# Softplus left in PSUM, u on VectorE and VectorE pairs in halves, in a two-layer Mamba block on eight cores

## Chip, cores and metric

One Trainium2 chip, eight cores. The batch of 16 images is split over them, two images for each core; no core talks to another. The metric is the device time in microseconds (us) of the slowest core: 2201.38 us, the median of 3 runs (2198.46 to 2209.26). The engines are named PE (TensorE), DVE (VectorE), ACT (ScalarE), POOL (GpSimd) and SP (SyncE, which here only issues DMAs). A core's 16 DMA engines are shared by all its transfers.

## What is computed

Each image x is 64 x 64 positions of 256 channels. Layer 0 adds a gate from a softmax over the positions; layer 1 is a Mamba block over sequences of T = 64 steps, and nearly all of the time goes there. Cut to what matters (J = 64 sequences of an image, 512 inner channels d, 16 states s):

```
x = x + gate(gn(x)) * gn(x)                     # layer 0
g = gn(x); xc, z = split(g @ W_in.T)            # layer 1
xc = silu(causal_conv4(xc) + conv_b)
dt_in, B, C = split(xc @ W_xproj.T)             # 16, 16, 16
dt = softplus(dt_in @ W_dt.T + b_dt)            # [t, d]
dA = exp(dt[t, d] * A[d, s])                    # A = -exp(A_log)
dBu = (dt * xc)[t, d] * B[t, s]                 # u = dt * xc
h_t = dA_t * h_(t-1) + dBu_t                    # one recurrence for each d, s
y = sum over s of h[t, d, s] * C[t, s]
y = (y + xc * D) * silu(z);  out = rmsnorm(y @ W_out.T) * ln_w + g
```

## The kernel before

Everything is float32. Channels lie on the 128 partitions, tokens along the free axis. The 4096 tokens of an image are cut into 8 groups of 512 tokens (8 sequences of 64 steps), and a group's 512 inner channels are 4 blocks of 128 partitions. One **step** of the kernel is the recurrence of one group. It has 32 **pairs** w = 0 to 31: pair w takes one state s = w mod 16 and two blocks at once (blocks 0 and 1 in the first half of the step, 2 and 3 in the second), so its tiles are 128 x 1024. A core runs 2 images x 8 steps = 16 steps. For each pair

- ACT writes the two decays dA = exp(dt * A) into PSUM, 512 columns each (L1227). It may start when the pair two before has let go of the PSUM slot (`hbank`, two slots).
- POOL multiplies u by the row of B into `drive` (L1326; three buffers, so POOL may be three pairs ahead of DVE's scans).
- DVE runs the recurrence over 1024 columns with one scan instruction (L1530).
- The product of the states by C is made by DVE (L1538) for 22 pairs of a step, and by POOL (L1315) for the 10 pairs of `POOL_PAIRS`. POOL makes the product of pair w in its turn for pair w + 2, behind that pair's drive. For a POOL pair the scan writes its states to SBUF instead of PSUM.
- PE adds the product to y in PSUM, 8 matrix products of 128 columns for each pair (L860). The sum of a POOL pair is queued behind that of the DVE pair after it (`sums`).

The rows of B and C are spread over the partitions by DMAs on SP's queue, 4 buffers each. The dt of the sequences' first steps is set to a huge number so that the decay there is 0 and the next sequence starts afresh (`end_joints`, the joints).

While step n scans group n, the same engines prepare group n + 1 (projection, convolution, z, x_proj, dt) and finish group n - 1 (gate, output product, norm, residual). There is no scheduler: tables at the head of the file say at which half pair v (v = 2w or 2w + 1) of a step each piece is issued, for each engine alone, and every engine goes through its list in order. `SOFTPLUS_ACT = (56, 62)`: ACT makes the softplus of the next group's blocks 0 and 1 at pair 28 and of 2 and 3 at pair 31 (L1152), each time with a load of the softplus table ahead and of the exp table behind. `U_POOL = (60, 60, 14, 26)`: POOL makes u of blocks 0 and 1 at pair 30, of blocks 2 and 3 at pairs 7 and 13 of the next step (L1293), each with its joints (L1299). `GATE_DVE`: DVE multiplies y by silu(z), block by block, at pairs 16 and 0 (L1497). `OUT_DVE` = (5, 10, 15, 21): DVE scales one output tile between a pair's scan and its product (L1480) and adds the residual behind it (L1486). `RT_ACT`: ACT makes the two halves of the residual (L1164) at pairs 29 and 30.

A gate at pair 16 waits until the sums of all 16 pairs before it are in PSUM. An image's first step has no output work (no group before it); its last step has no projection work, and in the first image's last step the layer-0 work of the second image runs beside it (turns, statistics, loads of x).

## Time and profile before

| what | us |
|---|---|
| median of 3 runs | 2201.38 (2198.46 to 2209.26) |
| the profiled execution | 2193.86 |
| its span on the profiled core | 2192.1 (the eight cores: 2179.1 to 2192.1) |
| DVE busy | 2004.3 (91%) |
| POOL busy | 1689.3 (77%) |
| ACT busy | 1482.3 (68%) |
| PE busy | 1436.5 (66%) |
| granted TensorE clock, mean of the core | 0.867 |

The span is from the first to the last instruction of the slowest core; the time of the same execution is 1.8 us longer. The busy shares are means over unlike stages: layer 0 (until 270 us and again from 1126 to 1333 us) hardly uses POOL, and the 16 steps use DVE and POOL almost without a gap, so a stretch of 105 us is the unit to look at. A DVE instruction's duration in the rows reaches about 0.09 us into the next one, so the time that one takes from the engine is the distance between two starts, called the pitch here.

### The profile page before, as it was taken

The page shows a single profiled execution, that of the slowest core. Times are in us where ns is not written, and L with a number is a line of the kernel's source. Part 1 is how long each engine was busy: PE and PEld are TensorE (multiplying, and loading weights), DVE is VectorE, ACT ScalarE, POOL GpSimd, SP SyncE. Part 2 cuts the span into 40 slices and gives each one's busy share as a digit, 9 for nine tenths or more (in the row PEclk, how much of TensorE's full clock was granted, in tenths as well). Part 3 has the DMA queues.
Part 4 walks back from the last instruction along what each step waited for, and adds up shares of the span by engine and source line. Part 5 has one row for each costly group of instructions (what it writes and reads, how often), then busy time and mean ns, then how long its engine had stood idle before and what let it go on. Part 6 is the DMA issues. An engine that isn't in the chain of part 4 may idle for free.

```text
span 2192.1 us, 21609 instructions; the slowest of 8 cores (2179.1 to 2192.1 us)
## 1 busy us (share of the span) xinstructions
PE 1436.5 (66%) x7092; PEld 979.2 (45%) x7092; DVE 2004.3 (91%) x1381; ACT 1482.3 (68%) x2179; POOL 1689.3 (77%) x836
## 2 busy tenths in 40 slices
PE   5000677878787878786660037778878787878755
PEld 2000345555455555555540024555545455555544
DVE  3799599999999999999889977999999999999997
ACT  3797357676767676767769926676776767676743
POOL 0000499999999999999830037999999999999995
PEclk9555899999999999998885569999999999999978
DMA  6100155555555554558840004455656555556553
GB/s 148 47 0 0 33 170 165 154 167 166 178 155 168 168 174 156 166 164 194 189 126 10 0 0 145 157 164 156 176 160 167 163 178 163 166 168 162 171 163 92
DMA packets 171161, 298.45 MB, mean 136 GB/s; under 512 B 20248, under 2 KB 38168, under 8 KB 170024
## 3 DMA queue, kind: packets, MB, share of 16 engines
q1 hardware_dynamic: 171048, 297.07, 46.8%
q8 instruction: 56, 0.92, 0.2%
q14 instruction: 57, 0.47, 0.1%
HBM read 287.46 MB, written 9.54 MB: 135 GB/s over the span
## 4 chain that ended last, share of the span: by engine, by line
DVE 38%; POOL 21%; issue 20%; ACT 10%; DMA 5%; PE 5%; SPq 1%; DVEq 0%; POOLq 0%; ACTq 0%
DVE psum L1530 21%; POOL drive L1326 12%; DVE prod L1530 7%; ACT arena L1068 6%; POOL prod L1315 6%; DVE arena L1408 6%; DMA arena<-bc_rows 2%; DVE prod L1538 2%; POOL xT L1343 2%; DMA bc_rows<-arena 1%; PE psum L616 1%; POOL arena L1293 1%; ACT psum L1227 1%; DVE arena L1497 1%; ACT arena L1080 1%
## 5 line engine op out<-in xcount | busy, mean ns | idle before, releaser
L1326 POOL TENSOR_TENSOR drive<-arena 128x1024 f32<-128x1024 f32 x512 | 1196.5, 2363 | 24.3 <-DMA arena<-bc_rows 19.7
L1227 ACT ACTIVATE psum<-arena,amat 128x512 f32<-128x512 f32 x1024 | 665.0, 682 | 413.2 <-DVE prod L1538 338.9
L1530 DVE TENSOR_TENSOR_SCAN psum<-psum,drive 128x1024 f32<-128x1024 f32 x352 | 803.9, 2284 | 46.1 <-POOL drive L1326 42.1
L860 PE MATMUL psum<-ident,prod 128*128 128x128 f32 x4096 | 584.5, 298 | 322.0 <-DVE prod L1538 315.9
L860 PEld LDWEIGHTS psum<-ident,prod 128*128 128x128 f32 x4096 | 503.1, 154 | 499.7 <-DVE prod L1538 477.7
L1538 DVE TENSOR_TENSOR prod<-psum,arena 128x1024 f32<-128x1024 f32 x352 | 430.5, 1223 | 39.7 <-DMA arena<-bc_rows 3.0
L1315 POOL TENSOR_TENSOR prod<-prod,arena 128x1024 f32<-128x1024 f32 x160 | 376.8, 2355 | 22.1 <-DVE prod L1530 21.4
L1530 DVE TENSOR_TENSOR_SCAN prod<-psum,drive 128x1024 f32<-128x1024 f32 x160 | 364.9, 2281 | 1.7 <-POOL drive L1326 0.8
L1343 POOL TENSOR_TENSOR xT<-xT,arena 128x512 f32<-128x512 f32 x32 | 39.3, 1267 | 376.9 <-DVE arena L1443 376.9
L1408 DVE CUSTOM_DVE_ANT_0 arena<-arena 128x4096 f32<-128x4096 f32 x64 | 280.8, 4422 | 14.5 <-ACT arena L1068 13.0
L1068 ACT ACTIVATE arena<-arena,nm,x1c 128x4096 f32<-128x4096 f32 x64 | 242.7, 3792 | 12.0 <-DVE num L1408 11.9
L647 PE MATMUL psum<-ident,gt 128*128 128x128 f32 x128 | 20.3, 331 | 295.8 <-DVE gt L1437 293.9
L754 PE MATMUL psum<-raw,cdiag 128*128 128x512 f32 x448 | 209.1, 593 | 1.5 <-ACT raw L1135 1.5
L647 PEld LDWEIGHTS psum<-ident,gt 128*128 128x128 f32 x128 | 19.4, 242 | 296.7 <-issue 152.8
L1293 POOL TENSOR_TENSOR arena<-arena 128x512 f32<-128x512 f32 x64 | 81.0, 1277 | 53.5 <-ACT arena L1152 53.5
L782 PE MATMUL psum<-win,arena 128*128 128x512 f32 x224 | 107.5, 603 | 2.6 <-DVE osb L1486 2.6
L808 PE MATMUL psum<-wout,arena 128*128 128x256 f32 x448 | 108.0, 385 | 0.0
L746 PE MATMUL psum<-arena,win 128*128 128x512 f32 x224 | 105.4, 593 | 0.0
L754 PEld LDWEIGHTS psum<-raw,cdiag 128*128 128x128 f32 x448 | 77.2, 190 | 62.8 <-issue 60.9
L808 PEld LDWEIGHTS psum<-wout,arena 128*128 128x128 f32 x448 | 84.3, 194 | 20.8 <-issue 11.5
L926 ACT ACT_TABLE_LOAD x61 | 78.3, 1283 | 7.0 <-DVE w3r L1563 5.9
L853 PEld LDWEIGHTS psum<-ddiag,arena 128*128 128x128 f32 x512 | 76.9, 235 | 13.6 <-issue 6.7
(147 smaller groups left out, 1374.4 us busy)
## 6 DMA issues: line engine op xcount, KB each, us to landing
arena<-bc_rows SPq DMA_DIRECT2D x1024, 256.0 KB, 4.1
arena<-x SPq DMA_DIRECT2D x32, 256.0 KB, 9.4
arena<-x_rows SPq DMA_DIRECT2D x8, 1024.0 KB, 6.9
out<-osb SPq DMA_DIRECT2D x32, 256.0 KB, 4.2
win<-win_t SPq DMA_DIRECT2D x1, 1024.0 KB, 12.2
bc_rows<-arena SPq DMA_DIRECT2D x16, 64.0 KB, 3.4
wout<-wout_t SPq DMA_DIRECT2D x1, 512.0 KB, 4.5
wx<-wxp SPq DMA_DIRECT2D x1, 256.0 KB, 8.7
```

Source lines behind the costliest of these rows:

```text
L746: mm = nc.tensor.matmul(pbank[:, 0, :], win[:, h, i * P:(i + 1) * P], g2[:, h, :], start=(h == 0), stop=(h == CC - 1))
L754: mm = nc.tensor.matmul(seq(pbank[:, 0, :]), cdiag[:, i, tap, :], raw[:, i, :, tap:tap + T], start=(tap == 0), stop=(tap == TAPS - 1))
L782: mm = nc.tensor.matmul(pbank[:, 1, :], g2[:, h, i * P:(i + 1) * P], win[:, h, DI:2 * DI], start=(h == 0), stop=(h == CC - 1))
L808: nc.tensor.matmul(bank[:, 0:C], yg[:, yg_slot(q, k), i * P:(i + 1) * P], wout[:, k, :], start=(k == 0), stop=(k == DK - 1))
L860: last = nc.tensor.matmul(ybank[:, kk, m * P:(m + 1) * P], prod[:, w % SLOTS, kk, m * P:(m + 1) * P], ident[:], start=False, stop=(w % NS ...
L1068: nc.scalar.activation(ee[:, i % 2, :], x0b, ACT.Exp, bias=nm[:, 2, i:i + 1], scale=x1c[:, i:i + 1], accum_out=den[:, i:i + 1]).then_inc(s ...
L1227: nc.scalar.activation(hbank[:, w % 2, kk, :], dt_sb[:, q, k, :], ACT.Exp, scale=amat[:, k, s:s + 1]).then_inc(s_da, 1)
L1315: nc.gpsimd.tensor_tensor(pair, pair, c_sb[:, w % 4:w % 4 + 1, :].to_broadcast([P, 2, GT]), ALU.mult).then_inc(s_pp, 1)
L1326: nc.gpsimd.tensor_tensor(drive[:, (n * PAIRS + w) % DRIVES, :, :], u_sb[:, q, 2 * half:2 * half + 2, :], b_sb[:, w % 4:w % 4 + 1, :].to_b ...
L1408: nc.vector.tensor_tensor_reduce(out=ee[:, i % 2, :], in0=ee[:, i % 2, :], in1=x2b, scale=1.0, scalar=0.0, op0=ALU.mult, op1=ALU.add, accu ...
L1530: nc.vector.tensor_tensor_scan(wide(state), wide(decay), wide(drive[:, (n * PAIRS + w) % DRIVES, :, :]), 0.0, ALU.mult, ALU.add).then_inc( ...
L1538: nc.vector.tensor_tensor(prod[:, w % SLOTS, :, :], decay, c_sb[:, w % 4:w % 4 + 1, :].to_broadcast([P, 2, GT]), ALU.mult).then_inc(s_pr, 1)
```

## The change

Five edits, which hang together.

1. Softplus (ACT) writes dt back into the PSUM bank that it read (`softplus`), and no longer to SBUF. A new instruction of ACT, `copy_dt`, copies it to SBUF later: blocks 0 and 1 at v = 58 (pair 29), blocks 2 and 3 at v = 64, which is pair 0 of the next step (`DT_ACT`). In an image's first group the four copies stand behind the four softplus.
2. u is made by DVE from that PSUM bank (`make_u` now in the vector block), two blocks between the scan and the product of pair 28 and two at pair 31 (`U_DVE`). POOL makes no u any more. The banks are free for PE only when both the copy and u are done, so PE waits for `s_u` wherever it waited for `s_dt`.
3. POOL sets the joints of two blocks with one instruction, at v = 60 (pair 30) and v = 68 (pair 2 of the next step) (`JOINTS_POOL`).
4. POOL gets an eleventh product by C: pair 13 is replaced by pairs 12 and 14 in `POOL_PAIRS`. DVE has 21 left.
5. A DVE pair with nothing between its scan and its product (`something_between`) runs in halves (`pair_in_halves`): scan of 512 columns, scan of 512, product of 512, product of 512, and the first scan waits only for the first decay.

Beside them the first half of the residual moves on ACT from pair 29 to pair 23 (`RT_ACT`).

```diff
@@ -69,16 +69,18 @@
 XC_ACT = (8, 18, 28, 38)
 CONV_ACT = (14, 24, 34)
 NORM_ACT = (2, 2)
-RT_ACT = (58, 60)
+RT_ACT = (46, 60)
 ZSILU_ACT = 12
 SILU_ACT = 44
 Z_ACT = (16, 26, 36, 48)
 XD_ACT = 52
 SOFTPLUS_ACT = (56, 62)
+DT_ACT = (58, 64)
+U_DVE = (28, 31)
 OUT_ACT = (10, 20, 30, 40)
 OUT_DVE = (5, 10, 15, 21)
 GATE_DVE = (16, 16, 0, 0)
-U_POOL = (60, 60, 14, 26)
+JOINTS_POOL = (60, 68)
 YG_ACT = (35, 35, 3, 3)
 
 
@@ -107,7 +109,7 @@
 
 
 
-POOL_PAIRS = (1, 4, 7, 10, 13, 17, 20, 23, 26, 29)
+POOL_PAIRS = (1, 4, 7, 10, 12, 14, 17, 20, 23, 26, 29)
 NP = len(POOL_PAIRS)
 ND = PAIRS - NP
 
...
@@ -585,6 +589,7 @@
                         pe.wait_ge(s_xtd, b * (NG * CC) + (q - 1))
                     elif b:
                         pe.wait_ge(s_dt, n * DK)
+                        pe.wait_ge(s_u, n * DK)
                         pe.wait_ge(s_zd, n * DK)
                         if q == 1:
                             pe.wait_ge(s_od, (n - 2) * GTILES + (1 + OUT_CREDIT))
...
@@ -1106,8 +1117,11 @@
                 nc.scalar.activation(xd, psum[:, 0, :], ACT.Copy).then_inc(s_xdd, 1)
                 for i in range(DK):
                     softplus(n, q, i, psum[:, 1 + i, :])
+                for i in range(DK):
+                    copy_dt(n, q, i, psum[:, 1 + i, :])
                 exp_ln_table()
                 act.wait_ge(s_dt, n * DK + DK)
+                act.wait_ge(s_u, n * DK + DK)
 
             def first_z(n, q):
 
@@ -1145,11 +1159,23 @@
                     for i in (2 * half, 2 * half + 1):
                         softplus(n, q, i, pbank[:, i % 2, :])
                     exp_ln_table()
+                copy_dts(v, n, q)
 
             def softplus(n, q, i, bank):
 
                 act.wait_ge(s_dtf, n * DK + (i + 1))
-                nc.scalar.activation(dt_sb[:, q, i, :], bank, ACT.Softplus, bias=bdt[:, i:i + 1]).then_inc(s_dt, 1)
+                nc.scalar.activation(bank, bank, ACT.Softplus, bias=bdt[:, i:i + 1]).then_inc(s_sp, 1)
+
+            def copy_dt(n, q, i, bank):
+
+                act.wait_ge(s_u, n * DK + (i + 1))
+                nc.scalar.activation(dt_sb[:, q, i, :], bank, ACT.Copy).then_inc(s_dt, 1)
+
+            def copy_dts(v, n, q):
+
+                for half in steps(DT_ACT, v):
+                    for i in (2 * half, 2 * half + 1):
+                        copy_dt(n, q, i, pbank[:, i % 2, :])
 
             def span(g):
                 return slice(g * GT, (g + 1) * GT)
@@ -1241,6 +1267,7 @@
                                 normalise(h, n + 1, g + 1)
                             project(v, n + 1, 1 - q, first)
                         if outp:
+                            copy_dts(v + 2 * PAIRS, n, q)
                             output(v, n - 1, proj)
                         if v == (ZSILU_ACT if proj else LAST_ZSILU_ACT):
                             z_silu(n, q)
@@ -1287,25 +1314,17 @@
 
         @block.gpsimd
         def _(pool):
-            def make_u(n, q, i):
-
-                pool.wait_ge(s_dt, n * DK + (i + 1))
-                nc.gpsimd.tensor_tensor(u_sb[:, q, i, :], dt_sb[:, q, i, :], xc_sb[:, q, i, :],
-                                        ALU.mult).then_inc(s_u, 1)
-
-            def end_joints(n, q, i):
-
-                pool.wait_ge(s_u, n * DK + (i + 1))
-                nc.gpsimd.tensor_tensor(seq(dt_sb[:, q, i, :])[:, :, 0:1], half_big[:], half_big[:],
-                                        ALU.add).then_inc(s_dtz, 1)
-
-            def project(v, n, q, blocks):
-
-                there = [i for i in steps(U_POOL, v) if i in blocks]
-                for i in there:
-                    make_u(n, q, i)
-                for i in there:
-                    end_joints(n, q, i)
+            def end_joints(n, q, half):
+
+                pool.wait_ge(s_dt, n * DK + (2 * half + 2))
+                first = dt_sb[:, q, 2 * half:2 * half + 2, :].rearrange("p k (j t) -> p k j t", t=T)[:, :, :, 0:1]
+                nc.gpsimd.tensor_tensor(first, half_big[:].to_broadcast([P, 2, GJ, 1]), half_big[:].to_broadcast([P, 2, GJ, 1]), ALU.add).then_inc(s_dtz, 2)
+
+            def project(v, n, q, halves):
+
+                for half in steps(JOINTS_POOL, v):
+                    if half in halves:
+                        end_joints(n, q, half)
 
             def multiply_by_c(n, w):
 
@@ -1330,9 +1349,9 @@
                         multiply_by_c(n, w - 2)
                     for v in (2 * w, 2 * w + 1):
                         if late:
-                            project(v, n, q, (2, 3))
+                            project(v + 2 * PAIRS, n, q, (1,))
                         if proj:
-                            project(v, n + 1, 1 - q, (0, 1))
+                            project(v, n + 1, 1 - q, (0,))
 
             for b in range(NB):
                 n0 = b * NG
@@ -1342,10 +1361,7 @@
                         pool.wait_ge(s_gx, b * (NG * CC) + (CC * c + h + 1))
                         nc.gpsimd.tensor_tensor(xT[:, h, c * GT:(c + 1) * GT], xT[:, h, c * GT:(c + 1) * GT],
                                                 gT[:, h, c * GT:(c + 1) * GT], ALU.add).then_inc(s_r1, 1)
-                for i in range(2):
-                    make_u(n0, 0, i)
-                for i in range(2):
-                    end_joints(n0, 0, i)
+                end_joints(n0, 0, 0)
                 step(n0, 0, True, True)
                 for p in range(NG // 2 - 1):
                     n = n0 + 2 * p
@@ -1472,6 +1488,11 @@
                     nc.vector.scalar_tensor_tensor(out=acc, in0=raw[:, i, :, tap:tap + T], scalar=cw[:, i, tap:tap + 1],
                                                    in1=acc, op0=ALU.mult, op1=ALU.add).then_inc(s_cvv, 1)
 
+            def make_u(n, q, i, bank):
+
+                dve.wait_ge(s_sp, n * DK + (i + 1))
+                nc.vector.tensor_tensor(u_sb[:, q, i, :], xc_sb[:, q, i, :], bank, ALU.mult).then_inc(s_u, 1)
+
             def scale_output(i, n, bank):
 
                 dve.wait_ge(s_sq, n * (3 * GTILES) + (3 * i + 3))
@@ -1497,6 +1518,8 @@
                 nc.vector.tensor_tensor(z, ybank[:, kk, :].rearrange("p (m e) -> p m e", m=GTILES), z,
                                         ALU.mult).then_inc(s_gy, 1)
 
+            first_halves = [0]
+
             def step(n, q, prev, proj, following):
 
 
@@ -1511,6 +1534,10 @@
                     if prev:
                         for i in steps(OUT_DVE if proj else LAST_OUT_DVE, w):
                             scale_output(i, n - 1, pbank[:, 1, :])
+                    if proj:
+                        for half in steps(U_DVE, w):
+                            for i in (2 * half, 2 * half + 1):
+                                make_u(n + 1, 1 - q, i, pbank[:, i % 2, :])
 
                 def after(w):
 
@@ -1518,8 +1545,38 @@
                         for i in steps(OUT_DVE if proj else LAST_OUT_DVE, w):
                             add_residual(i, n - 1, pbank[:, 1, :])
 
+                def something_between(w):
+
+                    return bool(steps(GATE_DVE, w) or (proj and steps(U_DVE, w)) or (prev and steps(OUT_DVE if proj else LAST_OUT_DVE, w)))
+
+                def pair_in_halves(w):
+
+
+                    slot = hbank[:, w % 2, :, :]
+                    for kk in range(2):
+                        dve.wait_ge(s_da, n * UNITS + (2 * w + kk + 1))
+                        if kk == 0:
+                            dve.wait_ge(s_db, n * PAIRS + (w + 1 + DRIVE_CREDIT))
+                        nc.vector.tensor_tensor_scan(slot[:, kk, :], slot[:, kk, :],
+                                                     drive[:, (n * PAIRS + w) % DRIVES, kk, :], 0.0, ALU.mult,
+                                                     ALU.add).then_inc(s_h if kk else s_ha, 1)
+                    first_halves[0] += 1
+                    row_there(dve, s_c, n, w)
+                    dve.wait_ge(s_sum, n * PAIRS + (summed_through(w - SLOTS) + SUM_CREDIT))
+                    dve.wait_ge(s_ha, first_halves[0])
+                    nc.vector.tensor_tensor(prod[:, w % SLOTS, 0, :], slot[:, 0, :], c_sb[:, w % 4, :], ALU.mult)
+                    dve.wait_ge(s_h, n * PAIRS + (w + 1 + H_CREDIT))
+                    nc.vector.tensor_tensor(prod[:, w % SLOTS, 1, :], slot[:, 1, :], c_sb[:, w % 4, :],
+                                            ALU.mult).then_inc(s_pr, 1)
+
                 for w in range(PAIRS):
                     half, s = divmod(w, NS)
+
+                    if not by_pool(w) and not something_between(w):
+                        pair_in_halves(w)
+                        if following is not None:
+                            ahead(w, following)
+                        continue
 
                     dve.wait_ge(s_da, n * UNITS + (2 * w + 2))
                     dve.wait_ge(s_db, n * PAIRS + (w + 1 + DRIVE_CREDIT))
@@ -1590,6 +1647,8 @@
                 layer0(b)
                 for j, i in enumerate(FIRST_DVE):
                     convolve(n0, j, i)
+                for i in range(DK):
+                    make_u(n0, 0, i, psum[:, 1 + i, :])
                 step(n0, 0, False, True, None)
                 for p in range(NG // 2 - 1):
                     n = n0 + 2 * p
```

**DVE, pairs 11 to 14 of a step inside an image.** `psum<-psum,drive` is a scan whose states stay in PSUM, `prod<-psum,drive` the scan of a POOL pair, `prod<-psum,arena` the product by C. Before (L1530 scan, L1538 product):

```order
L1530 SCALAR_TENSOR_TENSOR psum<-psum,drive 128x1024
L1538 TENSOR_TENSOR prod<-psum,arena 128x1024
L1530 SCALAR_TENSOR_TENSOR psum<-psum,drive 128x1024
L1538 TENSOR_TENSOR prod<-psum,arena 128x1024
L1530 SCALAR_TENSOR_TENSOR prod<-psum,drive 128x1024
L1530 SCALAR_TENSOR_TENSOR psum<-psum,drive 128x1024
L1538 TENSOR_TENSOR prod<-psum,arena 128x1024
```

And after the change (L1560 and L1587 scans, L1567 and L1569 half products):

```order
L1560 SCALAR_TENSOR_TENSOR psum<-psum,drive 128x512 x2
L1567 TENSOR_TENSOR prod<-psum,arena 128x512
L1569 TENSOR_TENSOR prod<-psum,arena 128x512
L1587 SCALAR_TENSOR_TENSOR prod<-psum,drive 128x1024
L1560 SCALAR_TENSOR_TENSOR psum<-psum,drive 128x512 x2
L1567 TENSOR_TENSOR prod<-psum,arena 128x512
L1569 TENSOR_TENSOR prod<-psum,arena 128x512
L1587 SCALAR_TENSOR_TENSOR prod<-psum,drive 128x1024
```

Pairs 11 and 13 are halved, and between the scans of 12, 13 and 14 there is now one product (of 13) where there were two (of 12 and 14).

**DVE, pairs 28 to 31 and the first scan of the next step.** Before:

```order
L1530 SCALAR_TENSOR_TENSOR psum<-psum,drive 128x1024
L1538 TENSOR_TENSOR prod<-psum,arena 128x1024
L1530 SCALAR_TENSOR_TENSOR prod<-psum,drive 128x1024
L1530 SCALAR_TENSOR_TENSOR psum<-psum,drive 128x1024
L1538 TENSOR_TENSOR prod<-psum,arena 128x1024
L1530 SCALAR_TENSOR_TENSOR psum<-psum,drive 128x1024
L1538 TENSOR_TENSOR prod<-psum,arena 128x1024
L1530 SCALAR_TENSOR_TENSOR psum<-psum,drive 128x1024
```

After; L1494 (`arena<-arena,psum`) is u from xc and the bank with dt:

```order
L1494 TENSOR_TENSOR arena<-arena,psum 128x512 x2
L1595 TENSOR_TENSOR prod<-psum,arena 128x1024
L1587 SCALAR_TENSOR_TENSOR prod<-psum,drive 128x1024
L1560 SCALAR_TENSOR_TENSOR psum<-psum,drive 128x512 x2
L1567 TENSOR_TENSOR prod<-psum,arena 128x512
L1569 TENSOR_TENSOR prod<-psum,arena 128x512
L1587 SCALAR_TENSOR_TENSOR psum<-psum,drive 128x1024
L1494 TENSOR_TENSOR arena<-arena,psum 128x512 x2
L1595 TENSOR_TENSOR prod<-psum,arena 128x1024
L1587 SCALAR_TENSOR_TENSOR psum<-psum,drive 128x1024
```

Two u stand behind the scan of pair 28 and two behind that of pair 31, each pair of them ahead of the product; pair 30 is halved.

**ACT, from the decays of pair 29 to those of pair 1 of the next step.** `psum<-arena,amat` x2 are the two decays of a pair. Before (L1152 softplus, L1164 residual):

```order
L1227 ACTIVATE psum<-arena,amat 128x512 x2
L1164 ACTIVATE arena<-xT,gn,rp 128x512
L1227 ACTIVATE psum<-arena,amat 128x512 x2
L1164 ACTIVATE arena<-xT,gn,rp 128x512
L1227 ACTIVATE psum<-arena,amat 128x512 x2
L1152 ACT_TABLE_LOAD
L1152 ACTIVATE arena<-psum,bdt 128x512 x2
L926 ACT_TABLE_LOAD
L1227 ACTIVATE psum<-arena,amat 128x512 x4
```

After (L1167 softplus in place, L1172 the copies, L1190 residual):

```order
L1253 ACTIVATE psum<-arena,amat 128x512 x2
L1172 ACTIVATE arena<-psum 128x512 x2
L1253 ACTIVATE psum<-arena,amat 128x512 x2
L1190 ACTIVATE arena<-xT,gn,rp 128x512
L1253 ACTIVATE psum<-arena,amat 128x512 x2
L1167 ACT_TABLE_LOAD
L1167 ACTIVATE psum<-psum,bdt 128x512 x2
L937 ACT_TABLE_LOAD
L1253 ACTIVATE psum<-arena,amat 128x512 x2
L1172 ACTIVATE arena<-psum 128x512 x2
L1253 ACTIVATE psum<-arena,amat 128x512 x2
```

Two copies stand behind the decays of pair 29 and two behind those of pair 0; one of the two residuals is gone from here.

## Rows read from the trace of the kernel before

**Rows 1.** Who waited for whom, 380 to 1000 us: total, times, longest

```profile
POOL prod L1315 <- DVE prod L1530: 8.9, 12, 1.1
...
DVE psum L1530 <- POOL drive L1326: 2.6, 5, 0.5
```

**Rows 2.** Timeline of DVE at a step's start: start, duration, line, tiles, count

```profile
1647.55 2.30 DVE L1530 TENSOR_TENSOR_SCAN psum<-psum,drive 128x1024 f32<-128x1024 f32 x1 [0.52 <-POOL drive L1326]
1649.76 1.27 DVE L1497 TENSOR_TENSOR arena<-psum,arena 128x512 f32<-128x512 f32 x2
1650.94 1.22 DVE L1538 TENSOR_TENSOR prod<-psum,arena 128x1024 f32<-128x1024 f32 x1
1652.08 2.28 DVE L1530 TENSOR_TENSOR_SCAN prod<-psum,drive 128x1024 f32<-128x1024 f32 x1
1654.27 2.27 DVE L1530 TENSOR_TENSOR_SCAN psum<-psum,drive 128x1024 f32<-128x1024 f32 x1
1656.68 1.23 DVE L1538 TENSOR_TENSOR prod<-psum,arena 128x1024 f32<-128x1024 f32 x1
1657.82 2.29 DVE L1530 TENSOR_TENSOR_SCAN psum<-psum,drive 128x1024 f32<-128x1024 f32 x1
```

**Rows 3.** Timeline of DVE, a pair with output work, and the next step's first scan

```profile
1663.58 2.27 DVE L1530 TENSOR_TENSOR_SCAN psum<-psum,drive 128x1024 f32<-128x1024 f32 x1
...
1667.60 2.29 DVE L1530 TENSOR_TENSOR_SCAN psum<-psum,drive 128x1024 f32<-128x1024 f32 x1
...
1752.50 2.30 DVE L1530 TENSOR_TENSOR_SCAN psum<-psum,drive 128x1024 f32<-128x1024 f32 x1 [0.50 <-POOL drive L1326]
```

**Rows 4.** Timeline of POOL, the end of a step

```profile
1742.66 2.50 POOL L1293 TENSOR_TENSOR arena<-arena 128x512 f32<-128x512 f32 x2
1745.12 0.36 POOL L1299 TENSOR_TENSOR arena<-half_big 128x8 f32<-128x8 f32 x2
1745.43 2.34 POOL L1326 TENSOR_TENSOR drive<-arena 128x1024 f32<-128x1024 f32 x1
1747.73 2.35 POOL L1315 TENSOR_TENSOR prod<-prod,arena 128x1024 f32<-128x1024 f32 x1
1750.04 9.41 POOL L1326 TENSOR_TENSOR drive<-arena 128x1024 f32<-128x1024 f32 x4
```

**Rows 5.** Timeline of ACT, around pair 22 and across the step's end

```profile
1722.62 1.30 ACT L1227 ACTIVATE psum<-arena,amat 128x512 f32<-128x512 f32 x2
...
1750.12 1.30 ACT L1227 ACTIVATE psum<-arena,amat 128x512 f32<-128x512 f32 x2
```

**Rows 6.** Timeline of DVE, the scan of pair 23

```profile
1724.00 2.28 DVE L1530 TENSOR_TENSOR_SCAN prod<-psum,drive 128x1024 f32<-128x1024 f32 x1
```

**Rows 7.** Timeline of PE, the sum of pair 15

```profile
1700.21 1.09 PE L860 MATMUL psum<-ident,prod 128*128 128x128 f32 x8 [1.74 <-DVE prod L1538]
```

**Rows 8.** Timeline of ACT in the first group

```profile
267.73 2.52 ACT L1227 ACTIVATE psum<-arena,amat 128x512 f32<-128x512 f32 x4
270.20 1.54 ACT L1116 ACTIVATE arena<-psum 128x512 f32<-128x512 f32 x3
```

**Rows 9.** Timeline of DVE, the first scan of the first image

```profile
271.62 2.30 DVE L1530 TENSOR_TENSOR_SCAN psum<-psum,drive 128x1024 f32<-128x1024 f32 x1 [14.28 <-POOL drive L1326]
```

**Rows 10.** Timeline of DVE, the second image's first two steps and its last

```profile
1333.67 2.30 DVE L1530 TENSOR_TENSOR_SCAN psum<-psum,drive 128x1024 f32<-128x1024 f32 x1 [13.46 <-POOL drive L1326]
...
1437.56 2.30 DVE L1530 TENSOR_TENSOR_SCAN psum<-psum,drive 128x1024 f32<-128x1024 f32 x1 [0.51 <-POOL drive L1326]
...
2067.55 2.30 DVE L1530 TENSOR_TENSOR_SCAN psum<-psum,drive 128x1024 f32<-128x1024 f32 x1 [0.51 <-POOL drive L1326]
...
2113.76 2.30 DVE L1530 TENSOR_TENSOR_SCAN psum<-psum,drive 128x1024 f32<-128x1024 f32 x1 [1.26 <-POOL drive L1326]
...
2172.26 1.23 DVE L1538 TENSOR_TENSOR prod<-psum,arena 128x1024 f32<-128x1024 f32 x1
```

**Rows 11.** Who waited for whom, DVE, 1005.4 to 1125 us (first image's last step)

```profile
DVE psum L1530 <- ACT psum L1227: 3.9, 4, 1.8
```

10 lines of the change are left out of this document (9 added, 1 removed).

## The prediction

> **What bounds the kernel now.** The table of busy times says DVE 91%, but it averages over layer 0 and the steps, so I went next to the timelines of one step. A steady step lasts from one first scan to the next: 1752.50 - 1647.55 = 104.95 us [rows 2, 3]. In it DVE waits once, 0.50 to 0.52 us at pair 0, for a drive of POOL [rows 1 to 3]. So DVE's own work is 104.45 us a step. The same step on POOL: its waits come to 8.9 us in 12 places from 380 to 1000 us, 5.9 steps [rows 1], 1.5 us a step, so its work is 103.4 us. Two engines are full at once, and neither can be shortened alone: POOL would hold DVE if DVE lost more than about 1 us. ACT waits for DVE in these steps and PE for DVE; both have room on the mean, but ACT is just in time in one place: the decays of pair 23 start at 1722.62 and last 1.30, and DVE's scan of that pair starts at 1724.00, 0.08 us behind their end [rows 5, 6].
>
> **DVE's prices, as pitches.** From rows 2: a DVE pair is 1657.82 - 1654.27 = 3.55 (scan to product 2.41, product to scan 1.14); a POOL pair is 1654.27 - 1652.08 = 2.19; the pair with two gates is 1652.08 - 1647.55 = 4.53, so two 512-column products of one PSUM and one SBUF tensor between scan and product cost 0.98. The scan-to-product pitch of 2.41 against 2.19 scan-to-scan shows a stall of 0.22: the product waits for the scan's end (1654.27 + 2.27) and starts 0.14 later, where unheld instructions overlap by 0.08. Two gates take 1.18, so a 512-column product is 0.59 against 1.14 for 1024 columns, which leaves 2 x 0.59 - 1.14 = 0.04 that each instruction pays whatever its length.
>
> **The change part by part, on DVE, steady step.**
> - One pair goes to POOL: 3.55 - 2.19 = 1.36 less.
> - Four u products, two at a time between a scan and its product, the gates' form: 2 x 0.98 = 1.96 more.
> - Pairs in halves: 21 DVE pairs less 7 with something between (0, 5, 15, 16, 21, 28, 31) are 14. No row has a scan of 512 columns. Bounds: if the whole pitch scales, 1.10; if it had the slope of a product (1.14 - 0.59 = 0.55 for 512 columns) only, 2.19 - 0.55 = 1.64. I take the product's fixed 0.04: (2.19 - 0.04)/2 + 0.04 = 1.115, since a scan takes twice a product's pitch at the same width, so its columns, and not its start, must make up the time. The halved pair is 2 x 1.115 + 2 x 0.59 = 3.41: the stall of 0.22 is covered (the first product needs a scan that ended 1.1 us ago, the second has the first product between), two more instructions cost 0.08. That is 0.14 less for each, 2.0 us for 14. Between the bounds the pair is 3.38 to 4.46.
> - Sum: 104.45 - 1.36 + 1.96 - 2.0 = 103.05.
>
> **On POOL.** Four u go: two take 2.46 from start to start, so 4.9 a step; the joints (two 0.31) become two instructions in place of four, 0.3 less; one product more, 2.31 [rows 4]. 103.4 - 4.9 - 0.3 + 2.3 = 100.5, now 2.5 us below DVE. The wait of 0.50 at pair 0 came from the two u ahead of drive 31; it goes. What is late next is at pairs 10 to 16, where POOL has three products close together. Let POOL be as far ahead as it may: its product of 7 starts when scan 7 has ended, and then come drives 10, 11, 12, product 10, drives 13, 14, product 12, drives 15, 16, product 14, at 2.31 to 2.33 each. Drive 15 is ready 21.1 us after the end of scan 7; DVE, with 3.41 for a halved pair, 2.19 for a POOL pair and 2.9 for pair 10 (2.19, the output work's 0.47 [rows 2, 3] and 0.22 that it can't hide there), wants it about 0.2 us earlier. Product 14 ends after 25.7 us. PE adds pair 14 only then (0.93 from start to start of 8 matmuls, 1.09 to their end [rows 7]), and the gate at pair 16 needs it: PE ends at 26.9 to 27.1 and DVE's gate is due at about 27.2. So 0 to 0.2 there. I count 0.15.
>
> **On ACT.** Four copies of 0.51 (three z copies take 1.54 [rows 8]) are 2.0 more a step; in place in PSUM I take softplus at its old price (decays write PSUM in 0.65 each, so 0.1 either way is the bound). At the step's end I walked the list: softplus of blocks 0 and 1 ends about 1.6 us ahead of their u (behind scan 28), the copies end before product 28 does, PE's dt products for blocks 2 and 3 start behind the sum of pair 28 and are there when softplus asks; softplus 2 and 3 ends about 1.6 us before their u. The exp table and the decays of pair 0 then end about 1.3 us before scan 0; before the change they ended 1752.50 - 1751.42 = 1.1 ahead [rows 3, 5]. The copies of blocks 2 and 3 stand between the decays of pairs 0 and 1, which wait for product 31 anyway. The copy's wait for u, the only added wait on ACT, has the decays of pair 30 (then of pair 1) queued behind it; those wait for a DVE product later than u, so nothing is lost. PE's added waits for u end before those for the copy. At pair 22 the silu chain of ACT is fixed and DVE arrives 0.14 sooner: 0.1 of waiting there. The residual moved to pair 23 (0.8) delays the decays of pair 24 to about 0.2 us before their scan: free, but with little cover. Without the move it would stand in the chain at the step's end.
>
> Steady step: 103.05 + 0.15 + 0.1 = 103.3, 1.65 less than 104.95; 12 such steps are 19.8.
>
> **First steps (2).** 1437.56 - 1333.67 = 103.89 before [rows 10], of which DVE works some 101.2: no output work (three pairs at 4.02 - 3.55 = 0.47, pair 10 at about 0.8) and no gates at pair 0 (0.98) [rows 2, 3]. After: -1.36 + 1.96 - 17 x 0.14 = 99.5; DVE is now ahead of POOL's drive 15 by 1.0 and of ACT behind the silu of z (pair 6) by 0.4, gate 0.2: 101.1. Gain 2.8, twice 5.6. In front of it DVE stood idle 14.28 us [rows 9], so the four u there are free; the four copies and the table put the first decays from 267.73 to about 269.8 and their end to 271.1, and the first scan waits for the drive until 271.62 all the same [rows 8, 9]. If the drive came earlier the copies would cost up to 2.
>
> **Last steps.** Second image: 2067.55 to 2173.4 (2172.26 + 1.14), 105.85, with waits of 1.26 and more for drives behind late u products [rows 10]. Work 104.3 - 1.36 - 14 x 0.14 = 101.0, plus 1.1 for drive 15: gain 3.7. First image: DVE waits for ACT, rows of C and POOL in turn [rows 11], and layer 0 of the next image follows behind PE, ACT and DMAs; I take 2 of a possible 0 to 4.
>
> Sum 19.8 + 5.6 + 3.7 + 2 = 31 us of the profiled execution's 2193.9 (span 2192.1): 2163. The median shown, 2201.4, lies 7.5 above that execution; the steps are the same there, so I take the 31 off it: 2170.
>
> **A rule against it.** Rows 2 give 0.04 us for one more instruction in a row of unheld ones, and a stall of 0.22 for a product that waits for its scan. The Trainium skill, page "VectorE: DVE Perf Modes", section "Rules for kernel authors", says to minimize the number of VectorE operations and not the semaphores, and its section on the TRN2 errata gives a PSUM-source instruction a fixed 120 cycles (0.125 us). By that, an estimate from the page, two more instructions cost 0.25 and save nothing but the stall, and halving would lose 0.03 a pair: 0.17 more than I take, 38 us over the steps, 2208. The trace disagrees on the stall, which it shows as real, and on the fixed part for products; for a scan no row here shows it.
>
> **Rivals.**
> 1. *The halves cost what they save, or more.* Place: each halved pair. Rows 2 have durations too: a product is 1.22 for 1024 and 0.635 (1.27 for two) or more for 512, so a fixed part of up to 0.13 could be charged whole to each added instruction if back-to-back halves don't overlap. Then the pair is 3.55 - 0.22 + 2 x 0.13 = 3.59 in place of 3.41, 0.18 x 14 = 2.5 a step, 16 steps 41: 2170 + 41 = 2211, slower. It decides from 31/(16 x 28) = 0.07 us above my 0.04 for each added instruction; half way, 2190 to 2201, is no change. For it: no row has a short scan. Against: the gates' 0.59 and the output work's 0.47 for two instructions of 256 columns show no such price.
> 2. *POOL's three products hold DVE.* Place: drive 15 and the gate at 16. If POOL arrives at product 7 a little late or the rows of C do, each step pays about 1 us more: 16 us, 2186. For it: my walk left 0.1 to 0.3 us. Against: POOL has 2.5 us to spare over the step.
> 3. *ACT becomes the bound.* Place: pairs 22 to 24 and the step's end. Half a microsecond a step would be 8 us: 2178. For it: 0.08 us of room at pair 23 [rows 5, 6]. Against: the first half scan needs only the first decay.
>
> **Chances.** Forecast 2170 (2162 to 2179): 0.54, with rival 3 as its upper part another 0.08; rival 2, 0.16; rival 1, slower 0.08 and even 0.10; a greater gain than forecast (scan pitch 1.10 and fewer waits, about 2158) 0.04. A measurement of this kernel tells 0.5%, 11 us, from no change, so faster means below 2190: 0.54 + 0.08 + 0.16 + 0.04 less 0.02 of rival 2's far end = 0.80; within 0.12; slower 0.08. The range, 2158 to 2197, leaves out rival 1's slower end and little more.
>
> **What would show it.** Right: halved scans of about 1.20 us duration and 1.12 pitch, half products at 0.59; first scans 103.3 us apart; no wait for POOL at pair 0; POOL idle 3 us a step. Wrong: a gap between the half scans; waits of DVE for drive 15, for PE at the gates of pair 16, or for ACT at pairs 23, 24 or 0; a drive or product of POOL longer than 2.36.

## The result

| | us |
|---|---|
| before, median of 4 runs | 2199.92 (2194.48 to 2209.26) |
| after, median of 4 runs | 2174.91 (2172.97 to 2175.38) |
| ratio after to before, 95% interval | 0.9886 (0.9856 to 0.9915) |
| the profiled execution after | 2175.38 |
| its span | 2173.6 (the eight cores: 2162.0 to 2173.6) |

Some executions of a kernel come in a slower state, with a lower granted clock on one die; the medians from here on are those of the fast runs alone, and where a ratio and a median differ (by 0.3% at most) some of these were slightly disturbed too.

The change saves 25 us, 1.1%. Forecast was 2170, inside a range of 2158 to 2197; 31 us were expected to go. From one profiled execution to the other it is 2193.86 - 2175.38 = 18.5 us, where the working gave 31, so the two traces leave 12.5 us to be explained. (These are the slowest core of each; on the mean of the eight cores the spans fall from 2187.5 to 2166.7, by 20.8 us.) The head of the page of the changed kernel:

```profile
PE 1441.6 (66%) x7092; PEld 996.1 (46%) x7092; DVE 2023.1 (93%) x1893; ACT 1511.1 (70%) x2243; POOL 1642.9 (76%) x756
...
L1560 DVE TENSOR_TENSOR_SCAN psum<-psum,drive 128x512 f32<-128x512 f32 x464 | 540.9, 1212 | 10.2 <-POOL drive L1345 6.9
```

DVE is busy 18.8 us longer than before though the kernel is shorter: in this sum each instruction reaches 0.08 to 0.09 into the next one, and there are more of them, so busy time is no measure of work here. The pitches are. The timeline of DVE in a steady step (start, duration, line, tiles, count), with halved pairs, the two u behind scan 28, and the first scan of the next step:

```profile
486.13 2.32 DVE L1560 TENSOR_TENSOR_SCAN psum<-psum,drive 128x512 f32<-128x512 f32 x2
488.36 0.67 DVE L1567 TENSOR_TENSOR prod<-psum,arena 128x512 f32<-128x512 f32 x1
488.95 0.68 DVE L1569 TENSOR_TENSOR prod<-psum,arena 128x512 f32<-128x512 f32 x1
489.55 2.33 DVE L1560 TENSOR_TENSOR_SCAN psum<-psum,drive 128x512 f32<-128x512 f32 x2
...
568.03 2.29 DVE L1587 TENSOR_TENSOR_SCAN psum<-psum,drive 128x1024 f32<-128x1024 f32 x1
570.23 1.26 DVE L1494 TENSOR_TENSOR arena<-arena,psum 128x512 f32<-128x512 f32 x2
571.41 1.22 DVE L1595 TENSOR_TENSOR prod<-psum,arena 128x1024 f32<-128x1024 f32 x1
572.54 2.28 DVE L1587 TENSOR_TENSOR_SCAN prod<-psum,drive 128x1024 f32<-128x1024 f32 x1
...
582.66 2.29 DVE L1587 TENSOR_TENSOR_SCAN psum<-psum,drive 128x1024 f32<-128x1024 f32 x1
```

A halved pair is 489.55 - 486.13 = 3.42, against 3.55 whole in [rows 2]: the two half scans take 2.23, the products 0.59 and 0.60, and the 0.22 between a scan and its product is gone. The pair with two u is 572.54 - 568.03 = 4.51, like the gates' 4.53. The step that begins at 479.43 is 103.23 long, without a wait that the rows show; the mean of the twelve steady steps is 103.55, against 104.99 before. The waits in the stretch of [rows 1], now (total, times, longest):

```profile
POOL prod L1334 <- DVE prod L1587: 9.9, 10, 2.1
POOL drive L1345 <- DMA arena<-bc_rows: 7.5, 5, 2.4
DVE psum L1560 <- ACT psum L1253: 0.8, 2, 0.4
POOL drive L1345 <- DVE psum L1587: 0.6, 1, 0.6
POOL arena L1321 <- ACT arena L1172: 0.6, 2, 0.3
DVE arena L1518 <- PE psum L871: 0.4, 2, 0.2
```

DVE's wait for a drive at pair 0 is gone; POOL idles 18.6 us in 5.9 steps, 3.1 a step (7.5 of the 18.6 are waits for rows of B). What is new is small here: gates that wait for PE. In the first step it is large. DVE's timeline, first step of the first image (only what waited):

```profile
271.40 2.30 DVE L1587 TENSOR_TENSOR_SCAN psum<-psum,drive 128x1024 f32<-128x1024 f32 x1 [3.90 <-ACT psum L1253]
...
293.51 2.29 DVE L1587 TENSOR_TENSOR_SCAN prod<-psum,drive 128x1024 f32<-128x1024 f32 x1 [0.37 <-ACT psum L1253]
...
310.72 2.35 DVE L1560 TENSOR_TENSOR_SCAN psum<-psum,drive 128x512 f32<-128x512 f32 x2 [0.27 <-POOL drive L1345]
...
317.65 2.35 DVE L1560 TENSOR_TENSOR_SCAN psum<-psum,drive 128x512 f32<-128x512 f32 x2 [1.21 <-POOL drive L1345]
...
325.01 1.29 DVE L1518 TENSOR_TENSOR arena<-psum,arena 128x512 f32<-128x512 f32 x2 [1.63 <-PE psum L871]
...
330.12 2.35 DVE L1560 TENSOR_TENSOR_SCAN psum<-psum,drive 128x512 f32<-128x512 f32 x2 [0.50 <-ACT psum L1253]
...
346.73 2.29 DVE L1587 TENSOR_TENSOR_SCAN prod<-psum,drive 128x1024 f32<-128x1024 f32 x1 [0.61 <-ACT psum L1253]
```

These six waits are 4.6 us (the first row is the start of the step). The gates of pair 16 (L1518) wait 1.63. PE's timeline and the granted clock (PEclk, the column behind POOL) of the same place say why:

```profile
314.30 2.08 PE L871 MATMUL psum<-ident,prod 128*128 128x128 f32 x16 [1.89 <-DVE prod L1569]
316.21 1.88 PE L763 MATMUL psum<-raw,cdiag 128*128 128x512 f32 x4
321.23 3.67 PE L871 MATMUL psum<-ident,prod 128*128 128x128 f32 x16 [3.13 <-DVE prod L1569]
324.70 3.11 PE L763 MATMUL psum<-raw,cdiag 128*128 128x512 f32 x4
...
318.00:321.20 3.20, 0.10 (x1) 0.00 (x0) 3.20 (x5) 0.00 (x0) 3.20 (x2) 0.87 0.51 193
321.20:325.00 3.80, 3.77 (x17) 3.77 (x18) 2.18 (x1) 1.31 (x2) 3.80 (x3) 0.50 0.42 99
```

PE sums pairs 13 and 12 in 2.08, does a convolution, is idle for 3.13, and then needs 3.67 for the same 16 matmuls for pairs 15 and 14: the clock is 0.50 in that stretch, the 1.2 GHz level. POOL's product of pair 14 does not hold them: PE starts them without a gap when DVE's product of pair 15 is there. In the kernel before the clock was low in the first step too, but only the 8 matmuls of pair 15 stood ahead of the gates, and the gates of pair 16 never waited:

```profile
320.00 3.02 PE L860 MATMUL psum<-ident,prod 128*128 128x128 f32 x16 [3.32 <-DVE prod L1538]
323.57 1.35 PE L860 MATMUL psum<-ident,prod 128*128 128x128 f32 x8 [0.55 <-DVE prod L1538]
```

The steady steps pay for the clock as well, some of them. The 16 matmuls ahead of the gates, in the changed kernel's third and fourth step (103.24 and 104.05 long):

```profile
529.88 1.97 PE L871 MATMUL psum<-ident,prod 128*128 128x128 f32 x16 [2.33 <-DVE prod L1595]
...
633.12 2.53 PE L871 MATMUL psum<-ident,prod 128*128 128x128 f32 x16 [2.32 <-DVE prod L1595]
```

On the eight cores together there are 96 steady steps. In 63 of them the granted clock over these 16 matmuls is 1.00 and the step is 103.27 long on the mean; in the other 33 it is 0.55 to 0.79, the matmuls take 2.41 to 3.49, and the step is 104.07 long, by a late gate and then by pair 18, whose decays come late behind it. In the kernel before, with 8 matmuls behind 1.74 us of idle time, it is 1.00 in all 96.

Where the 18.5 us went, from step start to step start (before minus after): 17.3 in the twelve steady steps; -0.7 and +0.3 in the two first steps; 0.9 and 1.5 in the two last; -0.9 between the images (softmax and layer 0); the rest is under 0.3.

### The profile page after: what moved, and what is told of

It is laid out like the page before. It is cut to its first block, busy times and chain, and to the rows that moved or that the text cites. A ratio compares the mean times of both kernels' runs of the same rounds, so it can differ in the third digit from the quotient of the medians.

```text
span 2173.6 us, 22161 instructions; the slowest of 8 cores (2162.0 to 2173.6 us)
## 1 busy us (share of the span) xinstructions
PE 1441.6 (66%) x7092; PEld 996.1 (46%) x7092; DVE 2023.1 (93%) x1893; ACT 1511.1 (70%) x2243; POOL 1642.9 (76%) x756
## 4 chain that ended last, share of the span: by engine, by line
DVE 38%; issue 23%; POOL 16%; ACT 10%; PE 8%; DMA 3%; SPq 1%; DVEq 0%; POOLq 0%; ACTq 0%
POOL drive L1345 10%; DVE psum L1560 8%; DVE psum L1587 7%; ACT arena L1079 6%; DVE arena L1424 6%; DVE prod L1587 6%; DVE prod L1569 4%; POOL prod L1334 4%; DVE prod L1595 3%; PE psum L871 2%; POOL xT L1362 2%; PE psum L621 1%; DMA arena<-bc_rows 1%; DVE prod L1567 1%; ACT arena L1091 1%
## 5 line engine op out<-in xcount | busy, mean ns | idle before, releaser
L871 PE MATMUL psum<-ident,prod 128*128 128x128 f32 x4096 | 572.9, 295 | 308.4 <-DVE prod L1569 190.6
L1560 DVE TENSOR_TENSOR_SCAN psum<-psum,drive 128x512 f32<-128x512 f32 x464 | 540.9, 1212 | 10.2 <-POOL drive L1345 6.9
L1334 POOL TENSOR_TENSOR prod<-prod,arena 128x1024 f32<-128x1024 f32 x176 | 415.3, 2360 | 34.9 <-DVE prod L1587 32.5
L1587 DVE TENSOR_TENSOR_SCAN prod<-psum,drive 128x1024 f32<-128x1024 f32 x176 | 401.7, 2282 | 4.9 <-ACT psum L1253 3.9
L1587 DVE TENSOR_TENSOR_SCAN psum<-psum,drive 128x1024 f32<-128x1024 f32 x104 | 237.8, 2286 | 11.6 <-ACT psum L1253 11.2
L652 PE MATMUL psum<-ident,gt 128*128 128x128 f32 x128 | 19.8, 325 | 295.3 <-DVE gt L1453 293.1
L763 PE MATMUL psum<-raw,cdiag 128*128 128x512 f32 x448 | 215.4, 608 | 0.0
L1567 DVE TENSOR_TENSOR prod<-psum,arena 128x512 f32<-128x512 f32 x232 | 156.8, 676 | 1.0 <-DMA arena<-bc_rows 1.0
L1569 DVE TENSOR_TENSOR prod<-psum,arena 128x512 f32<-128x512 f32 x232 | 157.6, 680 | 0.0
L652 PEld LDWEIGHTS psum<-ident,gt 128*128 128x128 f32 x128 | 18.8, 236 | 296.2 <-issue 151.8
L1595 DVE TENSOR_TENSOR prod<-psum,arena 128x1024 f32<-128x1024 f32 x104 | 126.7, 1218 | 0.3
```

The costliest lines, as they stand in the source:

```text
L763: mm = nc.tensor.matmul(seq(pbank[:, 0, :]), cdiag[:, i, tap, :], raw[:, i, :, tap:tap + T], start=(tap == 0), stop=(tap == TAPS - 1))
L871: last = nc.tensor.matmul(ybank[:, kk, m * P:(m + 1) * P], prod[:, w % SLOTS, kk, m * P:(m + 1) * P], ident[:], start=False, stop=(w % NS ...
L1334: nc.gpsimd.tensor_tensor(pair, pair, c_sb[:, w % 4:w % 4 + 1, :].to_broadcast([P, 2, GT]), ALU.mult).then_inc(s_pp, 1)
L1560: nc.vector.tensor_tensor_scan(slot[:, kk, :], slot[:, kk, :], drive[:, (n * PAIRS + w) % DRIVES, kk, :], 0.0, ALU.mult, ALU.add).then_inc ...
L1569: nc.vector.tensor_tensor(prod[:, w % SLOTS, 1, :], slot[:, 1, :], c_sb[:, w % 4, :], ALU.mult).then_inc(s_pr, 1)
L1587: nc.vector.tensor_tensor_scan(wide(state), wide(decay), wide(drive[:, (n * PAIRS + w) % DRIVES, :, :]), 0.0, ALU.mult, ALU.add).then_inc( ...
```

## The experiments

The ratios are to the kernel before; the changed kernel is 0.9886. Length of a step is the distance between its first scan and the next step's, on one core.

**1 to 4: each part alone.** The first three take parts out of the changed kernel, the fourth puts one into the kernel before.

```diff
-                    if not by_pool(w) and not something_between(w):
+                    if False:
```

> The changed kernel with every VectorE pair whole again (11 GpSimd products, u on VectorE as changed). My theory: VectorE's own work sets the step, and a halved pair is 0.13 us shorter (3.42 against 3.55), so 14 pairs of a step, 17 of a first one, cost 1.8 to 2.2 us a step: some 28 us over 16 steps, about 2203, level with the kernel before; distance of first scans 105.3 to 105.5. Rival (the gain is u's and the eleventh product's, the halves only move waits about): within 8 us of the changed kernel, 2175 to 2183.

```diff
-POOL_PAIRS = (1, 4, 7, 10, 12, 14, 17, 20, 23, 26, 29)
+POOL_PAIRS = (1, 4, 7, 10, 13, 17, 20, 23, 26, 29)
```

> The changed kernel with the ten GpSimd products of before (13 in place of 12 and 14). VectorE works 3.42 - 2.19 = 1.2 us more a step. Theory A (the eleventh product gave back part of its worth as waits at drive 15 and at the gates of pair 16): steady step 104.2 to 104.7, first steps no longer than with eleven, in all 8 to 14 us above the changed kernel, 2183 to 2189, and the waits of VectorE for PE at the gates of pair 16 fall from 1.4 to 1.6 in the first steps to under 0.3. Theory B (the waits have nothing to do with it): the full 16 x 1.2 = 19.5 us, about 2194, with the gate's waits as they were.

Both edits together:

> The changed kernel with whole pairs and ten GpSimd products: of the change there is left that u is made by VectorE from PSUM and dt copied afterwards. Theory: u costs VectorE 1.96 us a step and frees GpSimd, which nothing then uses; the wait of 0.5 at pair 0 goes: +1.45 a step, 16 steps 23 us above the kernel before, 2215 to 2225, slower. Rival (GpSimd's late u held more than the 0.5 that shows at pair 0): within 0.5% of the kernel before.

The function `pair_in_halves`, its semaphore and its call from the loop over the pairs, put into the kernel before:

> The kernel before with its VectorE pairs in halves and nothing else. Theory: GpSimd is full at 103.4 us of work in a step of 104.95 and becomes the bound; the halves shorten VectorE's work by 0.13 x 16 = 2.1 us but the step only by 0.5 to 1.4, waits of VectorE for drives grow by the rest; 8 to 20 us less than before. Rival (VectorE alone is the bound, GpSimd keeps up): 2.1 us a step, 33 us less, about 2167, faster than the changed kernel.

| kernel | median us | ratio (95%) | steady step, no wait at its gates |
|---|---|---|---|
| whole pairs, 11 products | 2204.16 | 1.0041 (1.0018 to 1.0064) | 104.94 |
| halves, 10 products | 2180.98 | 0.9945 (0.9917 to 0.9974) | 104.35 |
| whole pairs, 10 products | 2209.21 | 1.0053 (1.0037 to 1.0069) | 106.32 |
| before with halves | 2184.55 | 0.9939 (0.9918 to 0.9959) | 104.18, mean |
| as changed | 2174.91 | 0.9886 (0.9856 to 0.9915) | 103.24 |
| before | 2199.92 | 1 | 104.99, mean |

The steady step is a sum. From 104.99, u on DVE costs 106.32 - 104.99 = 1.33 (two pairs at 4.51 - 3.55, less the wait of 0.5 that goes); halving 15 pairs gives 106.32 - 104.35 = 1.97, 0.131 a pair, and with eleven products 104.94 - 103.24 = 1.70 for 14, 0.121 a pair; the eleventh product gives 1.38 with whole pairs (1.36 is a pair's difference), but 1.11 in place of 1.22 with halves, and 0.8 there on the mean of 103.55.

In the medians the halves are worth 29 us, by the ratios 34: experiment 1 met its theory (2203), and its rival fell. Not all of that is DVE's own work. On the eight cores the mean steady step of whole pairs is 105.81, 2.26 above the changed kernel's. Of these 1.70 are the work; the rest is the clock at the gates, which is low in 58 of its 96 steady steps, 1.36 us each, against 33 at 0.80.

Experiment 2 lies 6 us above the changed kernel in the medians (on the mean of the eight traced cores 8.4, by the ratios 13), where theory A had 8 to 14 and theory B 19.5. The steady step is 104.35, as theory A had it, and the first steps are 102.0 on the mean of the eight cores, 1.2 shorter than with eleven products though DVE has more to do in them. The waits of DVE for PE at the gates, over the whole run, for the changed kernel:

```profile
DVE arena L1518 <- PE psum L871: 10.5, 10, 2.1
```

with ten products:

```profile
DVE arena L1518 <- PE psum L871: 3.2, 2, 1.7
```

and for whole pairs with eleven:

```profile
DVE arena L1518 <- PE psum L871: 14.7, 12, 2.0
```

With ten, the only two that are left are the final gates of an image, which waited before too (3.5 in 2). So the eleventh product at 12 and 14 gave back 7 us at the gates, and theory A holds.

Experiment 3 is slower than the kernel before, but by 9 us in the medians and 15 in the profiled executions' spans, where its theory had 23: the 1.33 comes in the twelve steady steps (16 us), and the first steps are 0.2 shorter than before. Its rival (within 0.5% in time) is missed by 0.03, less than the interval can tell; the steady step of 106.32 is what speaks for the theory.

Experiment 4 shows why the parts had to come together. DVE's waits from 440 to 1000 us of core 2:

```profile
DVE psum L1563 <- POOL drive L1327: 6.7, 6, 1.1
DVE psum L1536 <- POOL drive L1327: 2.5, 5, 0.5
```

and POOL's in the same stretch:

```profile
POOL prod L1316 <- DVE prod L1563: 4.1, 11, 0.6
POOL drive L1327 <- DMA arena<-bc_rows: 0.2, 1, 0.2
```

DVE now waits 1.7 us a step for POOL, and POOL only 0.8 for anything: its 103.4 us of work hold the step at 104.2. The halves save DVE 2.1 (17 pairs) and the step 0.8. The theory held; the rival's 2167 fell.

**5, 10, 11: the eleventh product elsewhere.**

```diff
-POOL_PAIRS = (1, 4, 7, 10, 12, 14, 17, 20, 23, 26, 29)
+POOL_PAIRS = (1, 3, 6, 8, 10, 13, 17, 20, 23, 26, 29)
```

> The changed kernel with its eleven GpSimd products at pairs 1, 3, 6, 8, 10, 13 (in place of 1, 4, 7, 10, 12, 14) and 17, 20, 23, 26, 29. Pair 15 is then summed alone in front of the gates, with 8 matmuls, as before the change. Theory A (the shortfall is the wait for the sum of pairs 15 and 14 at the gates of pair 16): waits of VectorE for TensorE at the gates of pair 16 fall from 7 us in eight places to none, steady step 103.2 on average (103.5 now), first steps 1.5 shorter, in all 6 to 10 us below the changed kernel, about 2166. Theory B (eleven products make GpSimd late wherever they stand): the waits move to drives behind pairs 8 and 10, time as the changed kernel's, 2172 to 2178.

```diff
+POOL_PAIRS = (1, 4, 7, 9, 11, 13, 17, 20, 23, 26, 29)
```

> The changed kernel with its eleven products at pairs 1, 4, 7, 9, 11, 13, 17, 20, 23, 26, 29: the pair behind ScalarE's silu of z (7) and the number of products ahead of drive 15 stay as they are, pair 15 is summed alone ahead of the gates, and pair 10, which has the output work behind its scan, is VectorE's, so that work covers the stall of its product. Theory: no gate wait but the last, no wait for ScalarE at pair 7; steady step 103.24 - 0.2 = 103.0 against 103.5 on the mean, first steps 1.5 shorter, in all 8 to 11 us below the changed kernel, 2164 to 2167. Rival (ScalarE, which makes the decays of pairs 8 to 12 beside its own z, conv and output work, becomes late as with products at 3, 6, 8): steady steps of 103.8 to 104.2 with waits for decays, 5 us or more above the changed kernel.

```diff
+POOL_PAIRS = (1, 4, 7, 10, 13, 17, 20, 23, 25, 27, 29)
```

> The changed kernel with six of its eleven products in the second half: pairs 1, 4, 7, 10, 13 as before the change, and 17, 20, 23, 25, 27, 29. Theory: the gates of pair 16 stand as before the change and don't wait; drive 15 and drive 13 in the first steps don't wait either; GpSimd's crowded stretch is 23 to 29, beside pairs 28 and 31 that u makes 1.0 us longer each, so it catches up there; steady step 103.1 to 103.4, in all 6 to 10 us below the changed kernel. Rival (GpSimd's lag at the step's end is handed on to pair 0, as the lag of u was before the change): a wait of VectorE for a drive at pairs 27 to 31 or 0 of 0.5 us or more a step, time as the changed kernel's or up to 8 us above.

All three took the gates' waits away but for the final gates of an image, and none is faster than the changed kernel. Medians and ratios are 2182.69, 0.9918 (0.9888 to 0.9949); 2184.07, 0.9944 (0.9916 to 0.9971); 2177.67, 0.9921 (0.9887 to 0.9954), so 8, 9 and 3 us more in the medians; their steady steps are 104.2, 104.35 and 104.1. The third is too near for the times to tell; on the mean of the eight traced cores it is 3.6 us longer. My theory missed each time. Of the first, theory B was right that waits move to a drive behind 8 and 10 (pair 11's), but more comes from ACT at pair 7, and the time is worse than it said; of the second, the rival's time came, by POOL's drives and not by ACT's decays; of the third, the rival came whole.

The third also isolates the first steps. With eleven products, but five and not six in the first half, they take 101.6 us on the mean of the eight cores, half a microsecond above the 101.1 that was forecast for the changed kernel, which takes 103.2.

DVE's waits in the second image's steady steps (1440 to 2010 us, 5.5 steps), products at 1, 3, 6, 8, 10, 13:

```profile
DVE psum L1560 <- ACT psum L1253: 2.4, 6, 0.5
DVE psum L1560 <- POOL drive L1345: 1.8, 6, 0.3
```

at 1, 4, 7, 9, 11, 13:

```profile
DVE psum L1560 <- POOL drive L1345: 7.4, 6, 1.2
```

and with six in the second half:

```profile
DVE psum L1587 <- POOL drive L1345: 3.2, 5, 0.6
```

A walk with two sums in it, made afterwards, finds POOL's waits: POOL goes drive w, then product w-2, at 2.32 to 2.34 each, and may start drive w only when scan w-3 has ended; DVE goes 2.19 for a POOL pair, 3.42 halved, 3.55 whole, plus what stands between. As an estimate it puts 1.1 to 1.4 in front of the scan of pair 14 for products at 9, 11, 13 (measured 1.22), 0.4 to 0.6 at pair 28 for 25, 27, 29 (measured 0.63), and 0 to 0.3 at pair 15 for the changed kernel (0.1). The prediction had walked the changed placement alone. That placement has some 0.2 us of room, not spare time: pair 10, which the output work makes 3.03 long, lets POOL catch up between 7 and 12. With the first placement there is also ACT: its silu of z, with two table loads of 1.28, stands ahead of the decays of pair 7, and a POOL pair at 6 brings DVE there 1.2 us earlier.

**6 and 9: work for TensorE in its idle stretch.**

```diff
+            def add_zeros(count):
+                for i in range(count):
+                    nc.tensor.matmul(ybank[:, i % 2, 0:P], wdt[64:P, 0:P], ident[64:P, :], start=False, stop=False, skip_group_check=True)
...
+                    if w == NS - 1:
+                        add_zeros(20)
                     if s == NS - 1:
```

> The changed kernel with 20 more matmuls of TensorE in each step, 128 columns wide and with a zero weight tile (they add nothing), in the stretch in which TensorE sits idle ahead of the sums of pairs 15 and 14. Theory A (the 16 matmuls of those sums are late because TensorE's clock fell to half while it was idle): the granted clock of the stretch of the sums in a first step rises from 0.50 to above 0.9, the 16 take 1.9 to 2.1 us in place of 3.67, the gate's wait in the first step goes from 1.63 to 0 to 0.3, all gate waits but the last one together under 2 us, and the time is 4 to 8 us below the changed kernel's. Theory B (the sums are late because GpSimd's product 14 is, or because they stand one behind the other): the waits stay within 0.4 us of what they were, the time too, or it rises since TensorE has more to do.

Ratio 0.9996 (0.9968 to 1.0024): 24 us lost. Theory A had a gain; theory B had left room for a rise, for the reason that came. PE in the first step, core 6, and its clock:

```profile
316.52 1.88 PE L763 MATMUL psum<-raw,cdiag 128*128 128x512 f32 x4
318.34 4.73 PE L880 MATMUL psum<-ident,wdt 64*128 64x128 f32 x40
323.00 1.97 PE L871 MATMUL psum<-ident,prod 128*128 128x128 f32 x16
...
321.20:325.00 3.80, 3.80 (x34) 3.67 (x33) 2.36 (x2) 1.30 (x2) 3.80 (x3) 1.00 0.26 86
```

The clock stays at 1.00 and the sums take 1.97, as theory A said (so too in all 96 steady steps of the eight cores), but each of my matmuls is two in the profile: 40 of 0.118, 4.73 us in a hole of 3.1 (2.3 in a steady step). The sums start 1.7 late and the gates wait 1.5 to 1.9 in nearly every step. Too much was put in; so once more with 8.

> The run with 20 zero matmuls put 40 passes of 0.118 us, 4.73 us, into an idle stretch of 3.1 us (2.3 in a steady step), so they pushed the sums back by what they saved. Here there are 8 of them, 16 passes, 1.9 us, less than the idle time in every step. Theory A (TensorE's clock, fallen while it is idle): the clock stays at 1.00 in the stretch of the sums, the 16 matmuls take 1.97, they start when product 15 is ready, and no gate at pair 16 waits more than 0.3 us outside the last steps; gate waits of the whole run under 4 us in place of 10.5, most of it the final gate's; 3 to 7 us below the changed kernel. Theory B (not the clock): gate waits of 1.4 to 1.6 in the first steps stay.

Median 2172.00, ratio 0.9877 (0.9847 to 0.9908): from the changed kernel's 2174.91 and 0.9886 not to be told apart. The trace says more. In the second image of core 0 none of the six steps that follow the first waits at its gates. On the eight cores together, with PE idle for some 0.35 us ahead of the sums in place of 2.3, the clock over the 16 matmuls is 1.00 in 92 of the 96 steady steps and never at the low level; those 92 are 103.27 long, where the changed kernel's 96 are 103.55. In the first steps the gates of the sixteen cases (eight cores, two images) waited 1.2 us on the mean in the changed kernel and 0.8 here: in 6 of 16 the clock fell all the same, though PE was idle for 1.0 only, as on core 6:

```profile
312.77 2.05 PE L880 MATMUL psum<-ident,wdt 64*128 64x128 f32 x16
315.84 3.56 PE L871 MATMUL psum<-ident,prod 128*128 128x128 f32 x16 [1.02 <-DVE prod L1577]
...
315.80:319.30 3.50, 3.46 (x17) 3.46 (x18) 2.19 (x1) 1.30 (x2) 3.50 (x3) 0.52 0.39 68
```

The four steady steps that are not at 1.00 are the second of the first image on cores 0 to 3, where the eight were too many: PE had a clock of 0.81 there, ran without a gap, and the gates waited 2.0. So the gate waits of the whole run are 7.1 us on core 0 where theory A had under 4, and its 3 to 7 us of gain did not show.

The changed kernel itself holds a clean case. Core 7 in the first step of the second image is idle just as long, and its clock does not fall:

```profile
1364.20 2.10 PE L871 MATMUL psum<-ident,prod 128*128 128x128 f32 x16 [2.09 <-DVE prod L1569]
1366.13 1.88 PE L763 MATMUL psum<-raw,cdiag 128*128 128x512 f32 x4
1371.14 2.08 PE L871 MATMUL psum<-ident,prod 128*128 128x128 f32 x16 [3.12 <-DVE prod L1569]
...
1373.32 1.29 DVE L1518 TENSOR_TENSOR arena<-psum,arena 128x512 f32<-128x512 f32 x2
```

2.08 for the 16, and no wait at the gate. Of the sixteen cases of the changed kernel, fourteen have the 16 matmuls at 3.0 to 3.7 us and a gate wait of 0.97 to 1.63; two have them at 2.08 and no wait. So the wait is the clock's, shown. That it falls because PE has too little to do ahead of the sums is shown for the steady steps, where 33 low cases of 96 became none when work was put into the hole; in the first steps 8 zeros left 6 of 16 low, 20 left none. When it falls stays open: core 7 kept it behind 3.12 us of idle time, and so did 63 steady steps behind 2.3.

**7: the gates one pair later.**

```diff
-GATE_DVE = (16, 16, 0, 0)
+GATE_DVE = (17, 17, 0, 0)
```

> The changed kernel with the gates of blocks 0 and 1 behind the scan of pair 17 in place of pair 16, 3.4 us later. Theory: the sums of pairs 15 and 14 have long ended, no wait for TensorE there; pair 16 comes in halves (3.42) and the gates stand unhidden behind a GpSimd pair's scan (1.18), 0.07 us a step more work; in all 4 to 8 us below the changed kernel. Rival (the gate's result is wanted by TensorE's transposes, which stand ahead of the sums of pairs 16 and on): a wait of VectorE for a product slot or of ScalarE takes its place and the time is the changed kernel's or more.

Ratio 1.0037 (1.0006 to 1.0068): 33 us slower than the changed kernel. The rival came; it had named no price, and the price is 2.15 us a steady step (105.39). ACT, then DVE, in the second image:

```profile
1613.21 1.19 ACT L1236 ACTIVATE arena<-psum 128x512 f32<-128x512 f32 x2 [2.82 <-PE psum L851]
1614.30 1.29 ACT L1253 ACTIVATE psum<-arena,amat 128x512 f32<-128x512 f32 x2
...
1611.80 1.26 DVE L1518 TENSOR_TENSOR arena<-psum,arena 128x512 f32<-128x512 f32 x2
1615.02 2.35 DVE L1560 TENSOR_TENSOR_SCAN psum<-psum,drive 128x512 f32<-128x512 f32 x2 [1.96 <-ACT psum L1253]
```

Behind the gates stand PE's transposes, behind them ACT's two copies back (L1236), and behind these on ACT the decays of pair 18: DVE waits 1.96 there in each step for what it handed on too late itself.

**8: ACT's residual back at the step's end.**

```diff
-RT_ACT = (46, 60)
+RT_ACT = (58, 60)
```

> The changed kernel with the first residual of ScalarE back behind the decay of pair 29 (position 58) from pair 23 (position 46). Theory: 0.8 us more of ScalarE's work stand in the chain at the step's end, softplus of blocks 2 and 3 and the decays of pair 0 come later; its cover was 1.3 to 1.6 us, so 0 to 0.5 us a step, 0 to 7 us above the changed kernel; the wait of VectorE for the decays of pair 23 goes. Rival (the end of the step has no cover left): 0.8 a step, 13 us above.

2176.89, 0.9878 (0.9839 to 0.9917): no difference, inside the theory's 0 to 7. Its steady steps without a gate wait are the changed kernel's. The cover at the step's end was real, and this part of the change is worth nothing measurable.

## Why the prediction held, and where it did not

- **The halves**: 3.41 forecast, 3.42 measured; the half scan's pitch 1.115 against 1.12. The Trainium skill, page "VectorE: DVE Perf Modes", section "Rules for kernel authors", asks for fewer operations, not fewer semaphores; by it and the 120 cycles (0.125 us) of that page's section on the TRN2 errata, an estimate, the pair would have lost 0.03. Here two more instructions cost 0.09 together and the stall of 0.22 is gone, 0.13 a pair, so the measurement goes against the rule in this place. Rival 1 is out, by the rows and by experiment 1.
- **u and POOL's work**: 0.96 more for two u (0.98 forecast); POOL idle 3.1 us a step (3). As forecast.
- **The prologue**: the first scan at 271.40 (271.62 before), in time as forecast, but it was to wait for the drive, and on seven of eight cores it is the decays that hold it, so the copies have used up the room that there was.
- **The steady step**: 103.3 forecast; 103.23 where nothing waits, 103.55 on the mean, so 17.3 in place of 19.8. The term that was short is that of drive 15 and the gate. It was put at 0.15 in every step; 0.1 came at the drive, and 0.8 more at the gate and pair 18 in four of the twelve, 0.27 on the mean. These four are the steps in which the clock over the sums is 0.69 to 0.75.
- **The step that failed: the first steps.** 101.1 forecast, 104.63 and 103.57 measured on the slowest core; a gain of 5.6 became a loss of 0.4. (On the mean of the eight cores 103.2 against 104.0 before, a gain of 1.6.) Work of 99.5 and waits of 1.6 were counted. The gate was put at 0.2, and measured 1.63 and 1.40 (1.20 on the mean of the sixteen). Two things in its price were wrong. It was PE's 0.93 and 1.09 for the 8 matmuls of pair 14 behind POOL's product, but 16 stand there, behind DVE's product of pair 15; and the price came from a steady step at full clock [rows 7], while in first steps PE mostly runs at half its clock there, 3.0 to 3.7 in place of 2.08. Drive 15 was put at 1.0 and measured 1.21; the waits of 0.27 (drive 13), 0.50 (pair 18) and 0.61 (pair 23) were not counted. They add up to 3.0 of the 3.5 missing. The 0.6 at pair 23 stands in all sixteen first steps.
- **The second image's last step**: 3.7 forecast, 1.5 measured, with gate waits of 1.63 and, at the end, 2.06 in place of 1.47.
- **First image's last step**: 2 forecast, 0.9 measured, and 0.9 lost again before the second image begins; a part of a step next to another bound was worth nothing.
- **The median came nearer than the working** (5 us against 12.5), because the profiled execution of before was one of its faster ones. That part of the hit is luck: on the profiled executions alone the working gave 2163, and 2175 came.
- **Rival 2** (POOL's close products hold DVE) named the right two places. Drive 15 takes about 1.0 in the first steps and 0.1 in the steady ones; the gate is PE's and its clock's, not POOL's. Experiments 5, 10 and 11 show that POOL stands close: each other placement has steady steps 0.8 to 1.1 longer than the changed kernel's without a wait, 0.5 to 0.8 longer than its mean.
- **Rival 3** (ACT becomes the bound): about 0.1 at pair 22 in a steady step, as counted; 0.4 and 0.6 at pairs 6 and 23 of the first steps, of which the 0.6 was not; experiment 8 shows that the step's end has cover.

None of the variants beats the changed kernel by what the runs can tell.

## What to carry to other kernels

Where an instruction waits for the one right before it on the same engine, cut both in halves and interleave them: it pays the stall less what two more instructions cost, provided the partner engine has room, else the gain stops at the partner's work. Take the price of work on an engine from the stretch where it is going to run, and not from a busy one: the same 16 matmuls took nearly twice as long here behind idle time. Look at the granted clock of the very stretch before the change: it was already low there. And when a placement has 0.2 us of room, walk every alternative as carefully before moving it; here the wait that was seen was the cheapest of those tried.

## What was not expected of the hardware

- The same 16 matmuls of 128 columns took 1.97 to 2.10 us at a granted clock of 1.00 and 3.67 at 0.50, on the same core and 7 us apart (2.08 and 3.67). Of sixteen like places fourteen had the low level behind 3.0 to 3.1 us of idle time; of the two that kept the high one, one had idled 3.12 and the other 1.57.
- Behind 2.3 us of idle time the clock was low in 33 of 96 places; behind 1.74 (the kernel before) and behind 0.35 (with zero matmuls in the hole) in none of 96 and 92.
- A plain fp32 matmul of 128 columns shows in the profile as two records of 0.118 us (20 written, 40 shown), the transposing one as a single record.
- A scan of 512 columns has a pitch of 1.12 us and one of 1024 columns 2.20: the start of a scan costs no more than a product's.
